# Batch 0's context keys and values alone in the first stage, with its own loads and more buffers; batch 1's inside the attention stage

**Profiler page.** The page is one execution under the profiler, slowest core; times in us unless marked ns, Lnnn a source line. Parts: engine busy times, 40 slices in busy tenths (PEclk is TensorE's granted clock), DMA queues, the critical chain, the costliest instruction groups (busy, mean ns, idle before and its releaser), DMA issues.

```text
span 1093.8 us, 17548 instructions; the slowest of 8 cores (1076.8 to 1093.8 us)
## 1 busy us (share of the span) xinstructions
PE 850.8 (78%) x6322; PEld 466.6 (43%) x6322; DVE 767.8 (70%) x1238; ACT 654.3 (60%) x1239; POOL 145.1 (13%) x383
## 2 busy tenths in 40 slices
PE   3474986473676878686768887888899999999997
PEld 2362864241333333333423333344455555555553
DVE  4543513249997989796889997648587688688870
ACT  2123222241384858584546887875786787788786
POOL 0320044120302120303010001111000000000000
PEclk9656987585597979697879999988999899999998
DMA  6876501421303140414031012214133224122200
GB/s 165 166 149 167 97 8 37 143 73 31 84 1 86 33 102 25 100 47 100 1 87 34 30 41 59 58 46 121 29 81 74 62 47 109 40 64 65 56 2 6
DMA packets 72124, 74.50 MB, mean 68 GB/s; under 512 B 10201, under 2 KB 63767, under 8 KB 69911
## 3 DMA queue, kind: packets, MB, share of 16 engines
q1 hardware_dynamic: 72038, 73.38, 28.3%
HBM read 49.38 MB, written 23.86 MB: 67 GB/s over the span
## 4 chain that ended last, share of the span: by engine, by line
PE 41%; ACT 14%; DVE 11%; issue 7%; DMA 7%; SPq 2%; POOL 1%; ACTq 0%; POOLq 0%; DVEq 0%
PE net_psum L1006 14%; PE net_psum L960 10%; PE net_psum L979 9%; ACT net_probs L1132 9%; ACT net_below L1119 3%; DMA k_cross<-net_side_parts 3%; PE net_psum L987 2%; DVE net_rest L1224 2%; DVE net_top_a L1220 2%; DVE net_partial L1234 2%; DVE net_stat_s L1234 2%; DVE net_top_b L1240 1%; PE net_psum L1081 1%; DMA net_side_in<-ctx_normed 1%; DMA net_side_in<-ctx_turned 1%
## 5 line engine op out<-in xcount | busy, mean ns | idle before, releaser
L1132 ACT ACTIVATE net_probs<-net_psum,net_exp_bias_plain 128x512 f32<-128x512 f32 (+1 forms) x464 | 282.7, 690 | 59.2 <-PE net_psum L979 58.8
L1234 DVE TENSOR_REDUCE net_partial<-net_psum 128x1 f32<-128x512 f32 (+1 forms) x416 | 251.9, 663 | 70.4 <-PE net_psum L960 70.2
L979 PE MATMUL net_psum<-qs_cross,ks_cross 128*128 128x256 bf16 (+1 forms) x1248 | 231.1, 281 | 37.3 <-ACT net_probs L1132 21.4
L960 PE MATMUL net_psum<-ks_cross,qs_cross 128*128 128x512 bf16 (+1 forms) x768 | 220.0, 356 | 48.9 <-DVE net_rest L1224 32.3
L1006 PE MATMUL net_psum<-net_probs,net_values_x 128*32 128x256 f32 (+1 forms) x2496 | 171.7, 389 | 17.0 <-ACT net_probs L1132 15.0
L979 PEld LDWEIGHTS net_psum<-qs_cross,ks_cross 128*128 128x128 bf16 (+1 forms) x1248 | 107.9, 101 | 146.8 <-ACT net_probs L1132 68.2
L1132 ACT ACTIVATE net_probs<-net_psum,net_exp_bias_topk 128x512 f32<-128x512 f32 (+1 forms) x208 | 133.7, 685 | 41.9 <-PE net_psum L987 40.3
L1220 DVE MAX8 net_top_a<-net_psum 128x8 f32<-128x1601 f32 x64 | 116.7, 1824 | 21.4 <-PE net_psum L960 21.4
L1119 ACT ACTIVATE net_below<-net_psum 128x512 bf16<-128x512 f32 (+1 forms) x208 | 115.5, 598 | 17.4 <-PE net_psum L979 17.2
L960 PEld LDWEIGHTS net_psum<-ks_cross,qs_cross 128*128 128x128 bf16 x768 | 68.6, 101 | 116.3 <-DVE net_rest L1224 37.8
L1240 DVE MAX8 net_top_b<-net_rest 128x8 f32<-128x1601 f32 x64 | 116.9, 1827 | 1.8
(11 more groups left out here) (260 smaller groups left out, 923.7 us busy)
## 6 DMA issues: line engine op xcount, KB each, us to landing
ks_cross<-k_cross SPq DMA_DIRECT2D x72, 300.2 KB
net_values_x<-v_cross SPq DMA_DIRECT2D x12, 432.0 KB, 3.9
k_cross<-net_side_parts SPq DMA_DIRECT2D x24, 192.0 KB
qs_cross<-q_parts SPq DMA_DIRECT2D x24, 150.0 KB, 7.1
v_cross<-net_side_rows SPq DMA_DIRECT2D x24, 144.0 KB
q_parts<-w_mod_sb SPq DMA_DIRECT2D x15, 192.0 KB, 2.2
q_parts<-w_first_sb SPq DMA_DIRECT2D x15, 192.0 KB, 2.2
k_cross<-front_parts SPq DMA_DIRECT2D x6, 384.0 KB, 8.7
```

Of the source, the lines that this page charges most:

```text
L960: last = pe.matmul(out[:, at:at + c1 - c0], qs[l][g][0:ROWS_ALL, h, qt * 128:qt * 128 + 128], ks[l][g][0:ROWS_ALL, h, c0:c1], start=True, ...
L979: last = pe.matmul(bank("st", l, n, u)[0:p, i * width:(i + 1) * width], ks[l][g][0:ROWS_ALL, h, c * 128:c * 128 + p], qs[l][g][0:ROWS_ALL, ...
L1132: act.activation(probs[0:p, slot["probs", l, n, c][0], q0:q0 + BANK], bank("st", l, n, u)[0:p, :], ACT.Exp, bias=exp_bias["topk" if kind = ...
L1234: dve.tensor_reduce(out, psum[:, first_bank, 0:k * width].rearrange("p (k n) -> p k n", k=k), AX.X, ALU.max, negate=True).then_inc(s_free[ ...
```

**Timings so far.**

- time before, three runs: 1095.85, 1110.91, 1111.98 us (median 1110.91)
- the profiled execution's own time: 1095.65 us
- its span (slowest core, core 3): 1093.8 us
- spans of the 8 cores: 1076.8 to 1093.8 us
- mean granted TensorE clock of the cores: 0.869 to 0.882
- busy on core 3: PE, DVE, ACT, POOL: 850.8, 767.8, 654.3, 145.1 us
- first instruction of `evidence` (DVE): 91.45 us
- first instruction of `net` (POOL): 178.35 us

**Reference program.**

```python
x = L0(x, cond, ctx)     # attention to the context as evidence, a router, 3 experts
x = L1(x, cond, ctx)     # window attention; kv = ctx @ w_kv + b_kv; top_k(q k^T / sqrt(8), 16), softmax, @ v; swiglu
x = L2(x, cond, ctx)     # self attention; kv = ctx @ kv_w + kv_b; full cross attention; gelu mlp
x = L3(x, ctx, cond)     # kv = ada_ln(ctx, cond) @ Wkv + bkv; full cross attention
```

**Modification.**

`front` issues its own loads, in another order, once it has begun (only the identity and the first piece are loaded ahead). It makes layer 1's keys and values for batch 0's four pieces alone (`NP`), with four key buffers and one value buffer per piece (in the space of `w_rest`, which is loaded later), and no longer stores the transposed context. Of the 8 memsets that DVE does first, 6 come later, and so does the silu on ACT. Only 3 blocks of `w_first` are waited for by `evidence`; its loads bring the others, then the keys, `w_rest` and `w_ctx`, and store the transposed context. In `net`, batch 1's layer 1 items join the side items (35 instead of 28), and a side item has rank -1 instead of 8 and may begin with fill j + 1 instead of j + 4.

```diff
 def front(...):
-    AHEAD = 3
+    AHEAD, RING = 3, 4
+    NP = sum(b == 0 for b, _, _ in items)
...
-        parts = [sb(f"parts{i}", [128, PARTS, BANK], BF16) for i in range(2)]
-        v_out = [sb(f"v_out{i}", [128, MAXT * VW]) for i in range(2)]
+        parts = [sb(f"parts{i}", [128, PARTS, BANK], BF16) for i in range(RING)]
+        v_out = [v_space[:, before[u] * VW:before[u + 1] * VW] for u in range(NI)]
...
             def _(sp):
+                load_first(sp)
                 for u, (b, r0, rows) in enumerate(items):
                     p, nt = min(128, rows), len(tiles_of[u])
-                    sp.wait_ge(turn_copied, u + 1)
-                    sp.dma_start(turned_dram[b, :, r0:r0 + rows], turned[b][:, r0:r0 + rows]).then_inc(raw_stored, 16)
+                    if u >= NP:
+                        continue
...
-                    if u == 2:
+                    if u == 3:
                         load_ahead(sp)
...
                 for u in range(NI):
-                    project(u)
+                    if u < NP:
+                        project(u)
...
-                        act.wait_ge(k_stored[u % 2], 16 * (u // 2))
                         act.wait_ge(remain_ready, u - 1)
+                    if u >= RING:
+                        act.wait_ge(k_stored[u % RING], 16 * (u // RING))
...
-                    if u >= 2:
-                        dve.wait_ge(v_stored[u % 2], 16 * (u // 2))
...
-                zero_spare(dve)
+                zero_spare(dve, 0, QUADS // 2)
                 for u in range(NI):
                     statistics(u)
-                    add_v_bias(u)
-                    remain(u)
+                    if u < NP:
+                        add_v_bias(u)
+                        remain(u)
                 normalise(0)
                 normalise(1)
+                zero_spare(dve, QUADS // 2, 2 * QUADS)
                 add_to_columns()
...
-SIDE_ITEMS = [(layer, b, r, min(T, LC - r)) for layer in (1, 2) for b in range(B) for r in range(0, LC, T)]
+SIDE_ITEMS = [(layer, b, r, min(T, LC - r)) for layer in range(3) for b in range(B) if (layer, b) != (0, 0) for r in range(0, LC, T)]
...
-            keys = [(("sidekeep", side_of[layer, b]), 2.2)] if layer > 0 else []
+            keys = [(("sidekeep", side_of[layer, b]), 2.2)] if (layer, b) in side_of else []
...
-        rank = B * QUADS
-        begun = ("fill", "x", *divmod(j + 4, HQ * QT))
-        add("SP", ("sidein", j), 0.06, [(begun, 0)] + ([(("side", j - SIDE), 0.2)] if j >= SIDE else []), rank)
+        rank = -1
+        begun = [(("fill", "x", *divmod(j + 1, HQ * QT)), 0)]
+        add("SP", ("sidein", j), 0.06, begun + ([(("side", j - SIDE), 0.2)] if j >= SIDE else []), rank)
...
         with nc.Block() as block:
             @block.sync
             def _(sp):
...
                 sp.dma_start(shared["ident_f"], p["ident_f"]).then_inc(ident_loaded, 16)
-                load_raw(0)
...
-                load_raw(1)
...
-                for u in range(2, len(ctx_items)):
-                    load_raw(u)
-                load_weights(sp, "mod")
...
+                load_raw(sp, 0)
...
         def load_for_evidence(sp):
...
-            load_weights(sp, "first")
+            dst, src, _ = weight_load("first")
+            sp.dma_start(dst[:, 0:3, :], src[:, 0:3, :]).then_inc(w_query_loaded, 16)
...
         def load_cross_operands(sp):
-            dst, src, loaded = weight_load("ctx")
-            sp.dma_start(dst[:, 2:, :], src[:, 2:, :]).then_inc(loaded, 16)
-            load_weights(sp, "rest")
+            dst, src, loaded = weight_load("first")
+            sp.dma_start(dst[:, 3:, :], src[:, 3:, :]).then_inc(loaded, 16)
             sp.wait_ge(spare_zero_cross, 2 * QUADS)
             for g in range(QUADS):
                 sp.dma_start(ks_cross[g][ROW_SHIFT:ROW_MASK, :, :], p["k_rows_cross"]).then_inc(rows_loaded_cross, 16)
                 load_k(sp, ks_cross[g], k_cross[0], 0, g, k_loaded_cross[g])
+            load_weights(sp, "rest")
+            dst, src, loaded = weight_load("ctx")
+            sp.dma_start(dst[:, 2:, :], src[:, 2:, :]).then_inc(loaded, 16)
+            for b in range(B):
+                sp.dma_start(ctx_turned[b], turned[b][:, :]).then_inc(turned_stored, 16)
```

More of the change, by code:

```diff
@@ L62, in _, with front @@
                     pool.sem_clear(range(first, end))
-def front(nc, tag, items, raw, raw_loaded, turned, turned_dram, normed_dram, k_dram, v_dram, norm_cols, cond_sb, silu_t, w, bias,
-          gate_rows, w_kv, k_bias, v_bias, ident, columns, plus_one, of_silu, gates, zero_spare, ready, load_ahead):
+def front(nc, tag, items, raw, raw_loaded, turned, normed_dram, k_dram, v_dram, norm_cols, cond_sb, silu_t, v_space, w, bias,
+          gate_rows, w_kv, k_bias, v_bias, ident, columns, plus_one, of_silu, gates, zero_spare, ready, load_first, load_ahead):
     n, n_gates, NI = len(of_silu), GATES, len(items)
@@ L93, in front @@
         remain_ready, middle_ready, low_ready = sem("remain_ready"), sem("middle_ready"), sem("low_ready")
-        raw_stored = sem("raw_stored")
-        norm_stored, k_stored, v_stored = ([sem(f"{what}_stored{i}") for i in range(2)] for what in ("norm", "k", "v"))
+        v_stored = sem("v_stored")
+        norm_stored, k_stored = ([sem(f"{what}_stored{i}") for i in range(count)] for what, count in (("norm", 2), ("k", RING)))
         out3 = out_ps[:, 0:n * B].rearrange("p (k b) -> p k b", k=n)
@@ L99, in _ @@
             def _(sp):
+                load_first(sp)
                 for u, (b, r0, rows) in enumerate(items):
                     p, nt = min(128, rows), len(tiles_of[u])
-                    sp.wait_ge(turn_copied, u + 1)
-                    sp.dma_start(turned_dram[b, :, r0:r0 + rows], turned[b][:, r0:r0 + rows]).then_inc(raw_stored, 16)
+                    if u >= NP:
+                        continue
                     sp.wait_ge(v_added, u + 1)
                     sp.dma_start(v_dram[b, r0:r0 + rows, :].rearrange("(c p) n -> p c n", p=p),
-                                 v_out[u % 2][0:p, 0:nt * VW].rearrange("p (c n) -> p c n", n=VW)).then_inc(v_stored[u % 2], 16)
+                                 v_out[u][0:p, 0:nt * VW].rearrange("p (c n) -> p c n", n=VW)).then_inc(v_stored, 16)
                     sp.wait_ge(low_ready, u + 1)
                     sp.dma_start(k_dram[b].rearrange("(i d) h n -> (d h) i n", i=PARTS)[:, :, r0:r0 + rows],
-                                 parts[u % 2][:, :, 0:rows]).then_inc(k_stored[u % 2], 16)
-                    if u == 2:
+                                 parts[u % RING][:, :, 0:rows]).then_inc(k_stored[u % RING], 16)
+                    if u == 3:
                         load_ahead(sp)
@@ L114, in _ @@
                     sp.dma_start(normed_dram[b, :, r0:r0 + rows], norm_turned[u % 2][:, 0:rows]).then_inc(norm_stored[u % 2], 16)
-                sp.wait_ge(raw_stored, 16 * NI)
+                sp.wait_ge(v_stored, 16 * NP)
                 for i in range(2):
-                    for stored in (k_stored, v_stored, norm_stored):
-                        sp.wait_ge(stored[i], 16 * len(range(i, NI, 2)))
+                    sp.wait_ge(norm_stored[i], 16 * len(range(i, NI, 2)))
+                for i in range(RING):
+                    sp.wait_ge(k_stored[i], 16 * len(range(i, NP, RING)))
             @block.gpsimd
             def _(pool):
-                for i in range(2):
+                for i in range(NP):
                     pool.memset(v_out[i][:, :].rearrange("p (n r) -> p n r", r=D + 1)[:, :, D:D + 1], 1.0).then_inc(ones_set, 1)
@@ L133, in _ @@
                                        ).then_inc(root_ready, 1)
+                    if u >= NP:
+                        continue
                     pool.wait_ge(middle_ready, u + 1)
-                    pool.tensor_tensor(parts[u % 2][:, 2, 0:rows], remains[u % 2][:, 0:rows], parts[u % 2][:, 1, 0:rows],
+                    pool.tensor_tensor(parts[u % RING][:, 2, 0:rows], remains[u % 2][:, 0:rows], parts[u % RING][:, 1, 0:rows],
                                        ALU.subtract).then_inc(low_ready, 1)
@@ L182, in make_gates @@
                 def make_gates():
-                    pe.wait_ge(k_taken, 2 * NI)
-                    pe.wait_ge(v_added, NI)
+                    pe.wait_ge(k_taken, 2 * NP)
+                    pe.wait_ge(v_added, NP)
                     for b in range(B):
@@ L206, in _ @@
             def _(act):
-                act.wait_ge(*ready["vectors"])
-                act.activation(silu_t[:, :], cond_sb[:, :], ACT.Silu).then_inc(silu_ready, 1)
                 def copy_raw(u):
@@ L218, in take_keys @@
                     if u >= 2:
-                        act.wait_ge(k_stored[u % 2], 16 * (u // 2))
                         act.wait_ge(remain_ready, u - 1)
-                    act.activation(parts[u % 2][:, 0, 0:rows], k_ps[u % 2][:, 0:rows], ACT.Identity, bias=k_bias).then_inc(k_taken, 1)
+                    if u >= RING:
```

(56 more changed lines are left out.)

15 lines of the change are left out of this document (1 added, 14 removed).

**Outcome.** The edit saved 4.4% of the run time.

| | before | after |
|---|---|---|
| median, lowest and highest of 4 runs | 1103.38 (1094.18 to 1111.98) us | 1046.97 (1045.62 to 1047.31) us |
| ratio, 95% interval | | 0.9559 (0.9536 to 0.9582) |
| profiled execution: its own time, its span | 1095.65, 1093.8 us | 1046.68, 1044.9 us |
| spans of the 8 cores | 1076.8 to 1093.8 us | 1033.9 to 1044.9 us |

The times of before fall into two groups, near 1095 and near 1111 us; the ratio compares undisturbed executions, near 1095 us, with those of after.

The account below looks back on a forecast made before the run. The prediction took stores, with no engine near full, to bound the front, and DVE layer 1's attention. Front gain 33 to 40 us against net loss 5 to 12: about 28 off; forecast 1078 us against 1110.9, range 1052 to 1102.

Parts of the forecast that it names:

- the front stage: Front, up to the start of evidence: evidence would start at 50 to 58 us, a gain of 33 to 40.
- The waits for key and value buffers end: Front: ACT's 15.7 us wait for a key buffer and DVE's 6.2 for a value buffer would end.
- Most memsets go to where DVE has room: Front: three quarters of the memsets would move to where DVE has room; no separate gain was given.
- The earlier begin: Front: the change would let work begin some 6 us earlier.
- The rest of the weights: Evidence: with the transposed context, they come back in its transfers and should stay hidden; no time was given.
- About 3.8 MB fewer bytes: Front: half the key and value stores and all transposed context stores leave, some 22 us of transfers at 168 GB/s.
- What stays: Front: loads until about 22 us, modulation matmuls about 10 us, normalised pieces with two store buffers about 17 us.
- The step that failed: Net: PE stalls for loads of 35 first-rank side items would fall ahead of fills and cost 5 to 12 us.
- The slower way out: Net: side items hold PE and ACT, giving back all and 20 us more, about 1130 us; slower by over 2%: 0.06.

**Why the time fell by 4.4%, and where the prediction missed.**

The kernel went from about 1095 us to 1047.0 us, a ratio of 0.956. The prediction said 1078 us with 1110.9 before, a ratio of 0.970: the right side, about 33 us of the 48. (Its own sum, a front 33 to 40 us shorter and a net 5 to 12 us longer, gives 28 us off, or 1083 us.) As a number, 1047 us lies 5 us under its range of 1052 to 1102, which was built on 1110.9 us as the time before; as ratios its range was 0.947 to 0.992 and holds the result.

**The main cause is the front stage, 32.7 us of the 42.0 us by which the median core is faster** (its end moves from 89.0 to 56.3 us; evidence and experts last 87.1 us in both). The prediction said 33 to 40 us, with evidence at 50 to 58 us. Fewer bytes in the front are the largest part of it, 16.6 us or more in the order in which the terms are taken below: 13.99 MB were moved before evidence in the kernel before and 8.76 MB after (medians of the 8 cores). Its reason, that transfers and not engines bound this stage, was right for the stretch from 30 to some 60 us and wrong for the idle one before it. Its terms were these:

- *The waits for key and value buffers end.* They were read as costs of their own (15.7 and 6.2 us). Four key buffers and a value buffer per piece, alone in the kernel before, made the front 1.8 us shorter, and the time ratio was 0.9982 (0.9948 to 1.0015). The waits were the symptom: DMA had almost nothing to do from 20 to 30 us (share 0.04, core 0), since DVE was in eight memsets ahead of the first statistics, and was full from 30 to 70 us. With more buffers the same bytes waited elsewhere.
- *Most memsets go to where DVE has room.* Splitting them, on top of the buffers, gave another 6.6 us, as it fills that gap (share 0.84 from 20 to 30 us). Six of the eight move, but the two that stay are of the four long ones: 8.3 of some 15 us move.
- *The earlier begin, "some 6 us".* PE's first matmul came 7.6 us earlier (12.9 to 5.3, medians). Taking only the begin from the kernel after cost 4.1 us. With all stores of before, but the new begin and order of loads and with 1.44 MB of `w_first` loaded after the front, the front was 7.7 us shorter than with buffers and memsets alone (80.6 to 72.9).
- *The rest of the weights, counted only as a load for evidence to hide.* Evidence did hide them (87.1 us in both kernels), but the 1.44 MB also leave the front, and the sum had no term for that; no run separates them from the rest of those 7.7 us.
- *About 3.8 MB fewer bytes, "some 22 us".* Storing the transposed context later (1.64 MB) gave 6.7 us with both batch entries in the front, and 1.9 us with one, where DMA has a gap under the moved memsets. Leaving out batch 1's keys and values (2.1 MB) gave 9.9 us. Together 16.6 us: the price by a mean rate of 168 GB/s was too high for bytes that partly run beside other work.
- *What stays: loads until about 22 us, 10 us of modulation matmuls, 17 us of normalised pieces.* The last was right: from the columns (39.2 us) to evidence (56.3) it is 17 us. Ahead of it two errors partly cancel: the matmuls that the columns need take 5.5 us and end at 25.5 (core 7), and DVE then takes 13 us that the sum did not have, for statistics, the first normalised pieces and the six memsets. That evidence came at 56.3 us, inside the range, is in part luck.

In order, 89.0 to 87.2 (buffers), 80.6 (memsets), 72.9 (begin, order of loads, late part of `w_first`), 66.2 (transposed context), 56.3 (batch 1). Since a step's worth depends on what else is there, another order would share the sum otherwise.

**The step that failed is the net: the prediction charged 5 to 12 us, and it gained 9.3.** It argued that first-rank side items would hold PE for their loads just ahead of the fills (the scores that PE makes for one search of DVE), and it saw no other effect of the rank. The loads do hold PE, but no longer than before (16.0 us in all on the slowest core before, 10.9 on the slowest core after, with seven more items), and DVE waited for PE ahead of a fill 15.3 us from 250 to 600 us, where it was 17.3. What it overlooked is the end of the queue. With rank 8 the 28 side items ran in bursts as late as 714 us, ACT waited 24.4 us for stores to free two buffers, and the last 4 of them fell into the time after layer 1's scores, where PE is the busiest engine (47.5 of 50 us from 650 to 700 us in the kernel after, DVE 33.1). The new order, alone in the kernel before, took 15.3 us off the net (907.5 to 892.2), 10.5 of them behind layer 1's scores, and gave a ratio of 0.9859 (0.9813 to 0.9904). The old order, put back into the kernel after with its 35 items, made the net 29.6 us longer and the kernel 1087.5 us: 11 items then came after layer 1's scores, PE's busy share from 650 to 700 us fell from 95% to 73%, and loads of side items stood in the chain of waits. The time behind the scores grew by 10.5 us for 4 late items and by 31.1 us for 11, so an estimate from these two is 2.6 to 2.8 us for each.

So the two parts of the change need each other. With the old order the net took 905 to 910 us with 28 side items (three kernels) and 927.8 with 35: batch 1's items would have cost some 20 us to save 9.9. With the new order it took 891.5 to 894.4 with 28 (three kernels) and 893.8 to 898.2 with 35 (three kernels): about 3 us by their means, of the size of the spread between such kernels. Only then does moving them out of the front pay.

The slower way out that the prediction named, a net that gives everything back at about 1130 us, did not come; the nearest to it is the kernel after with the old order, at 1087.5 us.

What stays open: how much of the order's gain is the rank and how much the earlier start (j + 1 instead of j + 4), which were changed together; how the 7.7 us are shared between the begin, the order of loads and the late part of `w_first`; whether the six moved memsets, which hold up the columns for 8.3 us while DMA's share is 0.26 (30 to 40 us, core 0), would cost less behind the columns; and why the cores end closer together (17 us from first to last before, 11 after in the profiled executions), which makes the slowest core's gain larger than the median core's. None of these was tried.

**What to carry to other kernels.**

A wait for a buffer tells who came last, not what it costs: look at the DMA share in slices of 10 us around it. If the engines were idle just before and full after, the remedy is to let the first store start earlier or to move bytes to where there is a gap, not another buffer. Background work in a static order belongs in the early phase that another engine bounds, even if it gets in the way there a little; left at low rank it piles up where nothing hides it, and the price can grow faster than the work (here 15.3 us with 28 items and 29.6 with 35, since 4 and 11 of them came late). And price such a move in both places before it is judged: here the same seven items cost about 20 us or about 3 us by their rank and earliest start.

**What the runs showed of the hardware.**

- Full DMA engines moved data at quite different rates in two stretches that follow each other. In the kernel after, core 0, the stretch from 10 to 20 us (weights and context loads) and that from 20 to 30 us (key and value stores with their short rows among them):

```profile
10.00:20.00 10.00, 9.92 (x54) 7.93 (x55) 5.29 (x24) 7.41 (x14) 4.03 (x6) 1.00 0.98 302
20.00:30.00 10.00, 6.11 (x48) 5.71 (x48) 9.35 (x51) 0.75 (x3) 8.43 (x15) 0.74 1.17 183
```

  302 GB/s at a share of 0.98, then 183 at 1.17. In this program a value row is 576 bytes and a key row of a piece 1024, against 13 KB for a row of `w_mod`. The Trainium skill's "DMA: Bandwidth & Descriptors", section "Why small descriptors are slow (HBM only)", names a fixed cost per packet and per descriptor, 27% of overhead for one of 256 bytes. The direction agrees, but the drop here is 39% with longer rows. The direction of the transfers and the eight cores at once differ too, and no run separates them.
- With the old order put back into the kernel after, five 128 KB loads of side items from 650 to 700 us took 5.0 us from issue to landing (median, core 4), and the two in the chain of waits 4.98 and 7.18, with the DMA engines at a share of 0.42 over those 50 us.
- The granted clock fell where PE stalled: 1.00 (2.4 GHz throughout) from 650 to 700 us with PE busy 47.5 of 50 us, and 0.76, a mean of stretches at 2.4 and at 1.2 GHz, in the kernel after with the old order put back, where PE was busy 36.5 of 50 us between waits for loads of 7.18 and 4.98 us.
